# Output projection of the last block started inside the last attention step, in three rounded terms

## The edit

The contexts of quads 0 to 6, and of the first half of quad 7, are turned in seven chunks (one chunk is one 128-wide column block of `ctx`, half of the rows) between the products of the last attention step. VectorE splits each chunk into a rounded high part and a rest (`evacuate`), and splits `wo` in the same way. The projection is then three products of rounded (F32R) operands, high by high, high by low, low by high, instead of one in fp32. `split_bias` of the output bias runs on VectorE in the last step. The product of row tile 0 is placed before the last values product; the last half of quad 7 is turned and split between the products of tiles 1 to 3. The two program blocks become one. The last step's score pieces use banks 2, 4, 5, 6 where they used 0, 1, 2, 4, 5, 6; banks 0 and 1 take the chunks. ScalarE no longer copies the turned contexts.

```diff
+                for k, (after, c, half) in enumerate(CHUNKS):
+                    if after == m:
+                        yield "chunk", k
...
+        CHUNKS = ((1, 0, 0), (2, 0, 1), (3, 1, 0), (4, 1, 1), (5, 2, 0), (6, 2, 1), (10, 3, 0))
...
-                    used.update({u: "unit" for u in range(SLOTS - 1)})
+                    used[2] = "unit"
...
+                    for n in range(0, QUADS):
                         mask(n, 0)
...
+                    pool.wait_ge(w_d, W_D)
+                    split_bias(pool, nc.gpsimd, 1, b4, own_steps, d_set)
...
                     contexts(QUADS - 1, 1)
...
+                    nc.scalar.activation(table[:, 0:1], eps[:, 0:1], ACT.Sqrt)
+                    for t in range(TILES):
+                        deviation(row1[:, t, 1:2])
+                        if t == TILES - 1:
+                            copy_own(0)
+                        deviation(row2[:, t, 1:2])
...
+                    def evacuate(k, c, half):
+
+                        bank = T_BANK + 1 if k == len(CHUNKS) else k % 2
+                        dve.wait_ge(d_tp, k + 1)
+                        high, low = (contexts_part(c, half, of) for of in (high_rooms, low_rooms))
+                        nc.vector.tensor_copy(high, psum[:, bank, :]).then_inc(d_ch, 1)
+                        dve.wait_ge(d_ch, k + 1)
+                        nc.vector.tensor_tensor(low, psum[:, bank, :], high.bitcast(F32), ALU.subtract).then_inc(d_ct, 1)
+
+                    def split_wo():
+
+                        nc.vector.tensor_copy(wo_h[:, :, :], wo[:, :, :]).then_inc(d_wo, 1)
+                        dve.wait_ge(d_wo, 1)
+                        nc.vector.tensor_tensor(wo_l[:, :, :], wo[:, :, :], wo_h[:, :, :].bitcast(F32),
+                                                ALU.subtract).then_inc(d_wo, 1)
+
+                    def last_step():
+
+                        for k, (_, c, half) in enumerate(CHUNKS):
+                            if k == 0:
+                                dve.wait_ge(w_d, W_D)
+                                split_wo()
+                                split_bias(dve, nc.vector, 0, bo, own_steps, d_bias)
+                            elif k == 1:
+                                invert(QUADS - 2, 1)
+                            elif k == len(CHUNKS) - 1:
+                                invert(QUADS - 1, 0)
+                            evacuate(k, c, half)
...
-                    for n in range(QUADS):
+                    for n in range(QUADS - 1):
                         step(n)
-                    tail_context()
+                    own_steps = Chain(dve, d_v)
+                    last_step()
...
+                    centre_router()
+                    dve.wait_ge(d_set, 3)
+                    first_stats(0)
+                    add_norm(0)
+                    for t in range(1, TILES):
+                        first_stats(t)
+                        if t == 1:
+                            tail_context()
+                        elif t == 2:
+                            evacuate(len(CHUNKS), QUADS // 2 - 1, 1)
+                        second_scale(t - 1)
+                        pick(t - 1)
+                        if t == TILES - 1:
+                            own_rows(0)
+                        add_norm(t)
...
+                    def turn_chunk(k, c, half, bank):
+
+                        for t in range(half * 4, half * 4 + 4):
+                            last = nc.tensor.transpose(psum[:, bank, t % 4 * P:(t % 4 + 1) * P], ctx[:, c, t, :],
+                                                       ident[:, :])
+                        last.then_inc(d_tp, 1)
...
+                            elif what == "chunk":
+                                _, c, half = CHUNKS[a]
+                                pe.wait_ge(c_ctx, 2 * (2 * c + 1) + half + 1)
+                                if a < 2:
+                                    pe.wait_ge(c_ac, before_step(QUADS - 1))
+                                else:
+                                    pe.wait_ge(d_ct, a - 1)
+                                turn_chunk(a, c, half, a % 2)
...
-                    values(QUADS - 1, NBATCH - 1, (QUADS - 1) % 4)
-                    pe.wait_ge(c_ex, len(line_bank))
-                    turned(*TAIL, PIECE_BANKS[0]).then_inc(c_tt, 1)
...
+                    def product(t):
+
+                        pe.wait_ge(d_ct, len(CHUNKS) + t // (TILES // 2))
                         for c in range(KC):
+                            high, low = (contexts_part(c, t // 4, of)[:, t % 4 * P:(t % 4 + 1) * P]
+                                         for of in (high_rooms, low_rooms))
+                            for k, (lhs, rhs) in enumerate(((high, wo_h), (high, wo_l), (low, wo_h))):
+                                nc.tensor.matmul(psum[:, Y_BANK + t % Y_RING, :], lhs, rhs[:, c, :],
+                                                 start=(c == 0 and k == 0), stop=False)
...
                     pe.wait_ge(w_d, W_D)
-                    turn(0)
-                    for t in range(TILES):
-                        if t + 1 < TILES:
-                            turn(t + 1)
-                        pe.wait_ge(d_ct, t + 1)
+                    pe.wait_ge(d_wo, 2)
+                    pe.wait_ge(d_set, 1)
+                    pe.wait_ge(d_bias, 1)
+                    product(0)
+                    add_bias(0, Y_BANK).then_inc(d_p, 1)
+                    values(QUADS - 1, NBATCH - 1, (QUADS - 1) % 4)
+                    for t in range(1, TILES):
+                        if t == 2:
+                            turned(*TAIL, T_BANK).then_inc(c_tt, 1)
+                        elif t == 3:
+                            pe.wait_ge(c_ac, before_step(QUADS - 1) + 1)
+                            turn_chunk(len(CHUNKS), KC - 1, 1, T_BANK + 1)
                         if t >= Y_RING:
                             pe.wait_ge(d_z, t - Y_RING + 1)
-                            nc.tensor.matmul(psum[:, Y_BANK + t % Y_RING, :], ct[:, t % 2, c, :], wo[:, c, :],
-                                             start=(c == 0), stop=False)
-                        if t == 0:
-                            pe.wait_ge(d_set, 1)
-                            pe.wait_ge(d_bias, 1)
+                        product(t)
                         add_bias(0, Y_BANK + t % Y_RING).then_inc(d_p, 1)
```

More of the change, by code:

```diff
@@ L14 @@
 import itertools
+import math
 import struct
@@ L1434, in layers @@
         b_stack.close()
-        wo = sb("wo", [P, KC, E])
+        wo_room = sb("wo", [P, KC * E])
+        wo, wo_h, wo_l = (a[:, :].rearrange("p (k n) -> p k n", n=E) for a in (wo_room, quad0_q_room, quad0_k_room))
         bo = sb("bo", [P, E])
@@ L1567, in layers @@
         with ExitStack() as sc_:
-            qs = [quad0_q] + [sb(f"qs{u}", [P, QH, S], BF16, stack=sc_) for u in range(1, 4)]
-            ks = [quad0_k] + [sb(f"ks{u}", [P, QH, S], BF16, stack=sc_) for u in range(1, 4)]
+            q_rooms = [sb(f"qs{u}", [P, QH * S // 2], F32R, stack=sc_) for u in range(1, 4)]
+            k_rooms = [sb(f"ks{u}", [P, QH * S // 2], F32R, stack=sc_) for u in range(1, 4)]
+            qs, ks = ([first] + [a[:, :].bitcast(BF16).rearrange("p (h s) -> p h s", s=S) for a in rooms]
+                      for first, rooms in ((quad0_q, q_rooms), (quad0_k, k_rooms)))
             pt = sb("c_pt", [P, PT_RING, 512], stack=sc_)
@@ L1595, in layers, with carved @@
             LOADS = STACKS
+            small = sb("d_small", [P, 1244], stack=sc_)
+            bias_rest = sb("d_bias_rest", [P, 2, 2, E], stack=sc_)
+            bias_high = sb("d_bias_high", [P, 2, 2, E], BF16, stack=sc_)
+            bias_parts = sb("d_bias_parts", [P, 2, E], BF16, stack=sc_)
+            def carved(room, shapes):
+                at_, found = 0, []
+                for shape, dt in shapes:
+                    n = math.prod(shape) * (2 if dt == BF16 else 4) // 4
+                    a = room[:, at_:at_ + n]
+                    if dt == BF16:
+                        a = a.bitcast(BF16)
+                    if len(shape) > 1:
+                        names = "abc"[:len(shape)]
+                        a = a.rearrange(f"p ({' '.join(names)}) -> p {' '.join(names)}", **dict(zip(names, shape)))
+                    found.append(a)
+                    at_ += n
+                assert at_ <= room.shape[1]
+                return found
@@ new lines, in contexts_part @@
+            def contexts_part(c, half, of):
+                room = of[c // 2]
+                return room[:, c % 2 * S + half * 512:c % 2 * S + (half + 1) * 512]
+            high_rooms, low_rooms = (q_rooms[0], k_rooms[0]), (q_rooms[1], k_rooms[1])
+            own_z, own_n = carved(vs[:, 0:2, :, :].rearrange("p u t n -> p (u t n)"), [((OWN_TILES, E), F32)] * 2)
+            xt, yo = carved(wo_room, [((KC, OWN), F32), ((OWN_TILES, E), F32)])
```

(162 more changed lines are left out.)

237 lines of the change are left out of this document (8 added, 229 removed).

## The computation

```python
# second layer, 32 heads of 16, causal
ctx = softmax(q @ k.T * scale + causal_mask) @ v        # (2, 1024, 512)
x = x + layernorm(ctx @ out_w + out_b)                  # the output projection
...
# last block: x_n = layernorm(x)
base = x_n @ W.T + b
logits = x_n[:, 107:-1].mean(1) @ router_W.T + router_b # needs every row of the batch
lora = sum_e routing[e] * 2 * (x_n @ A_e.T) @ B_e.T
x = x + layernorm(base + lora)
```

## Baseline

| what | value |
|---|---|
| median of 3 executions | 637.56 us (634.96 to 638.14) |
| profiled execution, its own time | 635.97 us |
| span of its slowest core (core 1), the one shown | 634.1 us |
| spans of the eight cores | 623.3 to 634.1 us |
| granted TensorE clock, mean of each core | 0.945 to 0.954 |
| busy share of the span: TensorE, VectorE, ScalarE, GpSimd | 92%, 75%, 44%, 39% |
| pieces of the last quad start, last values product ends | 549.33 us, 573.0 us |
| VectorE busy, 545 to 570 us | 1.7 of 25 us |
| ScalarE busy, 545 to 570 us | 22.3 of 25 us |
| the last block begins | 575.5 us |
| ScalarE's load of the square root's table | 1.28 us |
| one ScalarE copy of a 128x512 PSUM bank | 0.60 us |

### One profiled run, no edit

The page is one execution under the profiler, slowest core; times in us unless marked ns, Lnnn a source line. Parts: engine busy times, 40 slices in busy tenths (PEclk is TensorE's granted clock), DMA queues, the critical chain, the costliest instruction groups (busy, mean ns, idle before and its releaser), DMA issues. The chain is left out here.

```text
span 634.1 us, 10277 instructions; the slowest of 8 cores (623.3 to 634.1 us)
## 1 busy us (share of the span) xinstructions
PE 581.2 (92%) x3386; PEld 348.7 (55%) x3386; DVE 475.7 (75%) x1193; ACT 281.8 (44%) x632; POOL 245.8 (39%) x381
## 2 busy tenths in 40 slices
PE   7989879999999988999755998999999999997996
PEld 3666548999999977888511333433434343333433
DVE  4779976956563697897787897999999899406884
ACT  1332342323231532232200485877878687893222
POOL 0699635115151506865503233342523335243000
PEclk8999987999998999999855698999999999999999
DMA  8521106300000011146649894472827401000000
GB/s 238 182 67 67 33 0 99 127 1 2 1 0 2 5 62 41 62 163 181 191 81 188 139 155 80 73 99 38 134 36 100 151 10 63 3 1 1 1 1 33
DMA packets 46027, 46.19 MB, mean 73 GB/s; under 512 B 7699, under 2 KB 32917, under 8 KB 45974
## 3 DMA queue, kind: packets, MB, share of 16 engines
q1 hardware_dynamic: 43328, 44.32, 31.1%
q10 hardware_dynamic: 2646, 1.21, 1.1%
HBM read 34.31 MB, written 11.01 MB: 71 GB/s over the span
## 5 line engine op out<-in xcount | busy, mean ns | idle before, releaser
L1714 ACT ACTIVATE c_pt<-psum 128x512 f32<-128x512 f32 (+3 forms) x384 | 158.2, 504 | 41.0 <-PE psum L1859 40.7
L186 DVE CUSTOM_DVE_ANT_0 c_junk<-psum,mixed 128x512 bf16<-128x512 f32 (+2 forms) x232 | 106.7, 490 | 11.0 <-PE psum L177 9.1
L1669 POOL TENSOR_SCALAR_AFFINE_SELECT c_pt<-c_pt 128x128 f32<-128x128 f32 x256 | 71.0, 292 | 82.6 <-ACT c_pt L1714 79.5
L189 DVE TENSOR_REDUCE row_mx<-psum 128x1 f32<-128x512 f32 x128 | 87.5, 684 | 15.0 <-PE psum L177 14.6
L177 PE MATMUL psum<-ks,qs 96*128 96x512 bf16 (+3 forms) x288 | 83.6, 341 | 5.3 <-DMA qs<-q_scr 5.1
L1859 PE MATMUL psum<-qs,ks 99*128 99x512 bf16 (+3 forms) x288 | 79.7, 330 | 2.7 <-DMA qs<-c_mp 2.5
L1881 PE MATMUL psum<-c_pt,vs 128*32 128x512 f32 (+3 forms) x768 | 79.6, 501 | 2.0 <-ACT c_pt L1714 2.0
L1859 PEld LDWEIGHTS psum<-qs,ks 99*128 99x128 bf16 x288 | 25.3, 97 | 50.9 <-ACT c_pt L1714 33.9
L1115 POOL TENSOR_TENSOR b_room<-b_room 128x256 f32<-128x256 f32 x32 | 21.4, 676 | 75.0 <-ACT b_room L1188 71.9
L177 PEld LDWEIGHTS psum<-ks,qs 96*128 96x128 bf16 x288 | 28.6, 100 | 36.3 <-DVE row_mx L186 13.3
L533 POOL TENSOR_TENSOR a_prod<-a_qkv 128x2048 f32<-128x2048 f32 x8 | 39.1, 4886 | 19.3 <-DVE a_qkv L389 19.3
(11 more groups left out here) (275 smaller groups left out, 1236.6 us busy)
## 6 DMA issues: line engine op xcount, KB each, us to landing
ks<-k_scr SPq DMA_DIRECT2D x36, 128.0 KB, 5.5
qs<-q_scr SPq DMA_DIRECT2D x36, 128.0 KB, 7.7
v_scr<-b_v SPq DMA_DIRECT2D x8, 512.0 KB, 3.5
vs<-v_scr SPq DMA_DIRECT2D x8, 512.0 KB, 9.3
stage<-in_w SPq DMA_DIRECT2D x6, 512.0 KB, 9.7
stage<-in_up SPq DMA_DIRECT2D x4, 512.0 KB, 10.9
stage<-in_down SPq DMA_DIRECT2D x4, 512.0 KB, 3.2
q_scr<-b_room SPq DMA_DIRECT2D x6, 256.0 KB, 3.2
```

The costliest lines, as they stand in the source:

```text
L186: return nc.vector.tensor_tensor_reduce(out=junk[:, 0:w], in0=psum_part[:, 0:w], in1=causal[:, 512 - w:512], scale=1.0, scalar=-3.4e38, op ...
L189: return nc.vector.tensor_reduce(most, psum_part[:, 0:w], X_AXIS, ALU.max)
L1669: nc.gpsimd.affine_select(out=blk, in_=blk, compare_op=ALU.is_ge, fill=0.0, base=0, pattern=[[1, P]], channel_multiplier=-1).then_inc(c_af, 1)
L1714: nc.scalar.activation(pt[:, p % PT_RING, 0:w], psum[:, line_bank[k], 0:w], ACT.Exp, scale=SCALE3).then_inc(c_ex, 1)
```

## Forecast, written ahead of the run

The prediction took TensorE as the last block's limit before and VectorE after the change. Tile 7's statistics about 5.4 us earlier, less 3.1 us for the last step, tail unchanged, gave -2.3 us: 635.2 us, range 630.8 to 639.5.

## On the chip

The kernel now needs 0.64% less time.

The changed kernel took 634.64 us (median of nine executions) against 637.17 us of the kernel before in the same comparison; the ratio is 0.9936 with an interval of 0.9913 to 0.9959, so 4.1 us faster, by 2.6 to 5.5 us. Two of the nine executions (650.04 and 660.31 us) fell into a slower state, in which the cores of one die show a lower clock; the ratio leaves them out. The profiled execution took 631.01 us, the span of its slowest core (core 7) is 629.2 us.

What follows compares the result with a forecast made beforehand.

Steps and rivals of the forecast that it cites:

- VectorE's pace: Last block: VectorE, busy 3.9 us a tile, near 4.1 with waits, becomes the limit; about 3 us gained for six tiles.
- the tail: Stretch behind tile 7, at the end of the last block: claimed unchanged.
- the allowance for waits: Last block: short waits raise VectorE's time from 3.9 to near 4.1 us a tile.
- The last contexts and their split: Last block, tiles 1 and 2: VectorE takes this extra work, costing 2 us.
- the 3.3 forecast: Last block: with 2.7 us of rounded product and turning out of the loop, TensorE needs about 3.3 us a tile.
- The last step: Last attention step: TensorE hardly has room for six turned chunks (3.5 us, some 0.9 in idle time); 3.1 us longer counted.
- The score banks: Last attention step: two banks fewer for score pieces leave ScalarE shorter of work, perhaps 0.5 us.
- the strongest way to a slower kernel: Last step: chunks wait for VectorE's 9 us of splits; 6 us lost, 3 more in step, 641 us; slower by over 0.5%: 0.15.
- The first tile: Tile 0's bias product moves into the last step, ending near 574.6, 6.5 us earlier; its square root's waits cost 2 us.
- ScalarE's copy, table load and root: Tile 0's root waits for the values product behind product 0, the last copy and the 1.28 us table load: 2 us.
- The split of the bias: Last block, kernel before: the split bias holds the first tile's bias product, which comes only at 580.90.

## Review

### Why the prediction was right, and which term was off

The kernel became faster by 0.64% (4.1 us, by 2.6 to 5.5; the last stretch alone 3.8 us), where 2.3 us were forecast. The direction held, and so did the mechanism: the tiles of the output projection go faster since TensorE has less to do for each and VectorE becomes the limit, the first tile is ready sooner, and the last attention step pays. Two of its terms missed: VectorE's pace was taken too slow, and the tail, the stretch behind tile 7 that was to stay unchanged, grew. That the sum came within 2 us is in part luck, as the misses lie on both sides: 2.8 us of gain and 1.4 us of cost were left out.

Main cause: the time from the last exponential of attention to the layer norm statistics of row tile 7 shrank from 41.0 to 32.6 us, by 8.3. This pays for a last attention step longer by 3.6 us and a stretch behind tile 7 longer by 0.9. (Times "from the peaks" count from VectorE's last write of the row peaks of the last quad; all are medians of eight cores.)

- **What the 8.3 us are.** Up to the normalisation of tile 0 it is 4.75 us (11.7 to 7.0), from there to tile 7's statistics 3.58 (29.2 to 25.6). With the fp32 product put back into the changed kernel tile 7's statistics began at 63.2 us from the peaks instead of 61.4, so rounding gives 1.8 of the 8.3 us, 0.6 of it ahead of tile 0's normalisation; joining the blocks and moving the turning gives the other 6.5, of which 2.4 lie in the tiles. There, with the fp32 product, TensorE's pace was 4.20 us and not 4.60: turning costs 0.59 us on the chain, but the product without turning ahead of it takes 3.63 us instead of 3.44. That turning in the loop was paid was shown in the kernel before too: with 0.33 us of it taken from each tile the pace fell from 4.60 to 4.27 us. The 4.1 us ahead of tile 0 are a difference, not isolated: the turning of tiles 0 and 1 ahead of the first product, a copy by ScalarE, the border between the blocks and the split of the bias are all gone from there. One of eight turnings is left in the loop, that of the second half of the rows for quads 6 and 7.
- **The rounded terms are the smaller part of the gain.** With the fp32 product in the joined kernel the ratio to the kernel before was 0.9935 (0.9902 to 0.9969), with the rounded one 0.9936; from the peaks the end came 0.9 us later. Rounding made TensorE faster than VectorE, so that VectorE set the pace, and half of the 1.8 us went to the clock (below): with the fp32 product the stretch behind tile 7 took 22.0 us, as in the kernel before.
- **The pace of VectorE: the term that was mis-sized.** The prediction took 3.9 us a tile from a window of 10 us in the kernel before (8.46 us busy in 2.17 tiles) and 4.1 with waits. The pace measured is 3.77 us, 0.33 less for each of the six tiles that it counted, 2.0 us. The window didn't hold whole tiles. Over three whole ones the same trace gives 11.13 us, 3.71 a tile:

```profile
594.06:607.85 13.79, 13.79 (x67) 6.25 (x71) 11.13 (x30) 3.22 (x9) 0.00 (x0) 1.00 0.00 1
```

Some 0.2 of the 0.33 us are the window's, the rest is the allowance for waits (3.77 less 3.71 leaves 0.06 for them, where 0.2 was allowed). The last contexts and their split, put at 2 us in tiles 1 and 2, cost 1.4: the distances there were 4.13 and 4.83 us instead of 3.77. TensorE needed some 3.6 us a tile (its row sums at 589.08 and 592.66, without a pause between) and not the 3.3 forecast, which cost nothing, as VectorE was slower.

- **The last step.** Forecast 3.1 us longer because TensorE had no room, measured 3.6. TensorE's room was the larger cause: with three of four transposes left out in the six chunks turned ahead of the last exponential (some 2.0 us of TensorE's time, at 0.33 us each) the step was 1.6 us shorter. The score banks were priced at 0.5 us; the kernel before with four banks instead of six had a step 0.8 us longer. The remaining 1.2 us, the one transpose left in each chunk among it, were not isolated.
- **The chunks did not wait for VectorE.** The prediction named this as the strongest way to a slower kernel, with 9 us for VectorE's splits of the weights and the bias. In the changed kernel they ran from 545.36 to 552.01 us, 6.7 us (the bias took 2.95, where it had taken 5.22), and VectorE then waited 1.69 us for TensorE's first chunk (start, us, what, idle before):

```profile
545.36 1.15 DVE L1916 CAST quad_q<-wo 128x2048 fp32r<-128x2048 f32 x1
546.54 2.59 DVE L1918 TENSOR_TENSOR quad_k<-wo,quad_q 128x2048 fp32r<-128x2048 f32 x1
...
551.33 0.68 DVE L1682 TENSOR_TENSOR d_bias_parts<-d_bias_rest,d_bias_high 32x512 bf16<-32x512 f32 x1
...
553.70 0.69 DVE L1910 CAST qs<-psum 128x512 fp32r<-128x512 f32 x1 [1.69 <-PE psum L2114]
```

- **The first tile.** The forecast let its bias product come 6.5 us earlier, the longer step left aside, and took back 2 us for ScalarE's copy, table load and root, 4.5 in all. Tile 0's normalisation came 1.2 us earlier with a step 3.6 us longer, so 4.75. The product of tile 0 made within attention is not what earns it: with the last values product put ahead of it the normalisation came 0.3 us earlier still, since it hangs on ScalarE. The Trainium skill, page ScalarE: Activation LUTs, section What ACT_TABLE_LOAD costs, has about 1283 ns for the load and another 1380 ns of drain for every switch to a different set. The load agrees, 1.28 us at 578.78; the copy before it had ended 0.02 us ahead, and the next activation began at 580.07, 0.01 us behind it, so the drain is not in this trace.
- **The split of the bias.** The prediction said that it held the first bias product of the kernel before. It did so by 0.35 us only; the fp32 product in front of it ended at 580.55 us, the split at 580.76:

```profile
580.90 0.38 PE L2190 MATMUL psum<-d_bias_parts,d_part_of 96*128 96x512 bf16 x1 [0.35 <-DVE d_bias_parts L2001]
```

- **The tail was not unchanged.** From tile 7's statistics to the end it takes 22.9 us instead of 22.0. TensorE, ahead of VectorE now, has nothing to do for 3.34 us before the row sums of tile 6. Its granted clock then falls to half, and four matmuls on zeros take 1.82 us on the chain where three took 0.65 at full clock (so 0.87 for four). With 15 matmuls on zeros added in that gap the last block's product began at 65.8 us from the peaks instead of 66.7, and the end came at 83.3 instead of 84.3, with 22.0 us behind tile 7's statistics. The Trainium skill, page TensorE: Matmul & The Clock Gate, section What's actually happening, has these two levels, 1.2 GHz after idleness and 2.4 GHz after sustained work. The trace agrees: 0.54 on average from 607 to 610 us on core 7, about the end of the gap, and 1.00 with the gap filled.
- **The same gap cost more on some cores.** Cores 0, 2 and 6 of the changed kernel, with the same gap, ended at 85.2 to 85.6 us from the peaks, the others at 84.1 to 84.3: there the clock was still at half when the last block's own product began. On core 0 that product took 4.40 us, on core 7 3.67; core 0, the window and the product:

```profile
609.50:611.50 2.00, 2.00 (x4) 0.96 (x3) 1.38 (x6) 1.73 (x4) 0.00 (x0) 0.50 0.00 0
```

```profile
610.00 4.40 PE L2247 MATMUL psum<-w,wo 128*128 128x512 f32 x8
```

The terms against each other: VectorE's pace gave 2.0 us more than forecast, the splits in tiles 1 and 2 cost 0.6 less, the first tile gave 0.2 more; the step cost 0.5 more and the tail 0.9. The 2.3 us forecast become 3.7, beside 3.8 measured in that stretch. (The forecast's own terms, 3 + 6.5 - 2 - 2, make 5.5 and not the 5.4 us that it goes on with.)

### What to carry to other kernels

Work moved out of an engine-bound loop into a stage where the same engine is full is paid there too: here turning left the loop, where with an fp32 product it was worth 0.40 us a tile, some 3 us, and the attention step grew by 3.6 us, 0.8 of it for two score banks fewer. By these numbers (an estimate) leaving the loop did little more than pay for the step; the net gain came with a tighter start of the first tile and the rounded product. Take an engine's pace from a window of whole iterations, not from a round number of microseconds. When a faster engine runs ahead of its partner, look at what it does next: here TensorE came back from 3.34 us of idleness at half its clock, just where the serial tail begins.

### What the runs showed of the hardware

- The clock after a wait depended on the core. Between attention and the last block TensorE has little to do for some 4 us. In the kernel before it came out of this at half clock on cores 4 and 6 (0.50 granted from 566.5 to 569.0 us on core 4), whose tile 0 was 0.9 us later than on the others. With one transpose instead of four in each turning it did so on cores 0, 1, 2 and 4, and for longer: the first fp32 product took 6.71 us, the next 3.43, and these cores ended 2.1 to 2.3 us later than the other four, which loses all that the shorter turning gained. Whether the edit made this more frequent, one execution of each can't say. In the changed kernel no core's clock fell there.
- One fp32 transpose of 128x128 costs 0.26 us on the chain, four in a row 0.59 us: not a quarter each.
- GpSimd's scaling of contexts took 1.47 us while VectorE rounded the weights, and 0.62 us at other times, on every core; in the kernel before it took 0.62 us at the same place too:

```profile
545.51 1.47 POOL L1775 TENSOR_TENSOR ctx<-c_raw,c_rec 128x256 f32<-128x256 f32 x1 [5.85 <-DVE c_rec L1902]
...
560.40 0.62 POOL L1775 TENSOR_TENSOR ctx<-c_raw,c_rec 128x256 f32<-128x256 f32 x1
```

- The split of the output bias took VectorE 5.22 us in the kernel before, where GpSimd split another bias at the same time, and 2.95 us in the changed kernel, where it ran apart from GpSimd's; the last of its six operations, kernel before and then changed:

```profile
579.73 1.03 DVE L2001 TENSOR_TENSOR d_bias_parts<-d_bias_rest,d_bias_high 32x512 bf16<-32x512 f32 x1
```

```profile
551.33 0.68 DVE L1682 TENSOR_TENSOR d_bias_parts<-d_bias_rest,d_bias_high 32x512 bf16<-32x512 f32 x1
```
